# Weights, transposes and VectorE work moved to other slots in a fused cross-attention and feed-forward kernel

### What does this kernel compute?

```python
# cross-attention, added to x
h = rmsnorm(layernorm(x), norm_w)
q, k, v = h @ wq.T, ctx @ wk.T, ctx @ wv.T          # 16 heads of 32
attn = softmax(where(mask, q @ k.T / sqrt(32), -inf))  # nan -> 0
x = x + sigmoid(h @ wg.T) * ((attn @ v) @ wo.T)
# feed-forward, added to x
y = layernorm(x)
thought = layernorm(y)[:, -1, :] @ agg_w + agg_b       # last row of each batch
for _ in range(4):
    thought = thought + gelu(layernorm(thought) @ d1_w + d1_b) @ d2_w + d2_b
out = y + sigmoid(y @ gate_w + gate_b) * (thought @ bc_w + bc_b)
x = x + layernorm(out)
```

### What was edited?

The key weights are loaded before the branch, the first rows of x after it. The gate weights get a buffer of their own. The first group's rows are turned into four PSUM banks. The warm-up has 8 matmuls instead of 18. The splits of wq go to ScalarE (high) and stay on VectorE (low). The first group computes two value tiles and two gate chunks around its first scores. Elsewhere products and statistics move to other places in each engine's list, and two projections are cut in two.

```diff
-HEAT = 18
+HEAT = 8
...
+        wg_raw, _ = (o_arena[:, i * KD * D:(i + 1) * KD * D].rearrange("p (k n) -> p k n", k=KD) for i in range(2))
...
+        open_bank = [ps_tr, ps_pv, ps_pt[:, 0, :], ps_pt[:, 1, :]]
...
                 load_w("wv", stage[:, :, :])
+                load_w("wg", wg_raw)
                 load_x(GB, B - GB, x_rest_loaded)
-                sp.wait_ge(low_made["wq"], KD)
-                load_w("wg", a_raw)
...
-            for b in range(GB):
-                load_x(b, 1, x_first_loaded[b])
-            sp.dma_start(ident[:, :], a["ident"]).then_inc(ident_loaded, 16)
-            sp.dma_start(pick[:, :], a["pick"]).then_inc(pick_loaded, 16)
+            load_w("wk", wk)
 
             def attend(geo):
                 load_ctx(geo, 0)
-                load_w("wk", wk)
+                for b in range(GB):
+                    load_x(b, 1, x_first_loaded[b])
+                sp.dma_start(ident[:, :], a["ident"]).then_inc(ident_loaded, 16)
+                load_w("wq", a_raw)
                 sp.dma_start(vecs[:, :, :], a["vecs"]).then_inc(vecs_loaded, 16)
-                load_w("wq", a_raw)
+                sp.dma_start(pick[:, :], a["pick"]).then_inc(pick_loaded, 16)
...
-                project_k(tail, 0, 0)
-                turn_x(0, 0)
-                project_k(tail, 0, 1)
-                turn_x(0, 1)
-                turn_x(0, 2)
-                project_k(tail, 0, 2)
-                turn_x(0, 3)
+                for m in range(3):
+                    project_k(tail, 0, m)
+                turn_x(0, 0, open_bank[0])
+                turn_x(0, 1, open_bank[1])
                 project_k(tail, 0, 3)
+                turn_x(0, 2, open_bank[2])
+                turn_x(0, 3, open_bank[3])
...
                     if is_first(g):
                         batch_scores(g, 0)
                         project_v(tail, g, 0)
+                        project_v(tail, g, 1)
+                        batch_scores(g, 1)
+                        project_g(g, 0)
+                        turn_half(g, 0, 0)
+                        project_g(g, 1, 0, 8)
+                        turn_half(g, 0, 1)
+                        project_g(g, 1, 8)
+                        mix_batch(g, 0)
...
                         turn_half(g, b - 1, 0)
-                        project_v(tail, g, 2 * b - 1)
+                        project_v(tail, g, 2 * b - 1, 0, 8)
                         turn_half(g, b - 1, 1)
                         if not is_first(g):
                             turn_back(g - 1, 2 * b - 1)
+                        project_v(tail, g, 2 * b - 1, 8)
                         mix_batch(g, b - 1)
...
                         mix_batch(g, 3)
-                        project_k(tail, n, 3)
-                        turn_x(n, 3)
+                        project_k(tail, n, 3, 0, 2)
+                        turn_x(n, 3, ps_tr)
+                        project_k(tail, n, 3, 2)
...
-                    if last:
-                        for k in range(KD):
-                            split_high("fg", k, tail.v_tiles * NG)
...
+                        if last:
+                            keep_x2(0, 0)
+                            split_high("fg", 0, tail.v_tiles * NG)
+                            split_high("fg", 1)
+                        raise_half(g, 3, 1)
+                        keep_g(g, 1)
+                        keep_half(g, 2, 1)
+                        if last:
+                            keep_x2(0, 1)
+                            split_high("fg", 2)
+                            split_high("fg", 3)
...
-                    shift_half(g, 0, 0)
-                    shift_half(g, 0, 1)
                     if not is_first(g):
                         gate_output(g - 1, 0)
+                    shift_half(g, 0, 0)
+                    if not is_first(g):
                         gate_output(g - 1, 1)
+                    shift_half(g, 0, 1)
...
                     if not is_first(g):
                         gate_output(g - 1, 3)
+                        if not last:
+                            statistics(n, 0)
...
+                        if last:
                             statistics1(g - 1, 2 * b - 2)
                             statistics1(g - 1, 2 * b - 1)
+                        elif is_first(g):
+                            statistics(n, 2 * b - 2)
+                            statistics(n, 2 * b - 1)
+                        elif b == 1:
+                            statistics(n, 1)
+                            statistics(n, 2)
+                        else:
+                            statistics(n, 3)
+                        if not last and b == 2:
+                            variance(n)
...
-                    for b in range(GB):
-                        statistics(n, b)
-                    variance(n)
-                    keep_batch_low(g, 2)
                     normalise(n, 0)
                     normalise(n, 1)
+                    keep_batch_low(g, 2)
...
+                    if not is_first(g):
+                        for b in range(GB):
+                            statistics1(g - 1, b)
...
+                    rstd_of(g + 1)
                     divide_half(g, 3, 0)
                     divide_half(g, 3, 1)
                     if is_first(g):
                         for k in range(KD):
                             split_low("wo", k)
-                    if not last:
-                        rstd_of(g + 1)
-                        split_ctx_low(tail, g + 1, 0)
-                        split_ctx_low(tail, g + 1, 1)
+                    split_ctx_low(tail, g + 1, 0)
+                    split_ctx_low(tail, g + 1, 1)
+                    if not is_first(g):
+                        rstd1_of(g - 1)
```

More of the change, by code:

```diff
@@ L458, in project, with turn_x @@
                     mm_uses.append((kind, count))
-            def turn_x(n, b, after=None):
-                if b:
+            def turn_x(n, b, bank, after=None):
+                if b and bank is ps_tr:
                     pe.wait_ge(xt_kept, GB * n + b)
@@ L469, in turn_x @@
                 for k in range(KD):
-                    t = pe.transpose(ps_tr[:, k * L:(k + 1) * L], normed[:, b % 2, k * P:(k + 1) * P],
+                    t = pe.transpose(bank[:, k * L:(k + 1) * L], normed[:, b % 2, k * P:(k + 1) * P],
                                      ident[0:L, 0:L])
@@ L483, in ctx_cols, with project_k, project_v @@
                 return ctx_t[:, k * geo.lot_keys:(k + 1) * geo.lot_keys]
-            def project_k(geo, i, m):
+            def project_k(geo, i, m, first=0, last=None):
                 project("k", KD * i + m + 1, P, geo.lot_keys,
                         [(wk[:, k, m * P:(m + 1) * P], ctx_cols(geo, k)) for k in range(KD)],
-                        [(w_loaded["wk"], 16), (ctx_loaded, 16 * i + 16)])
-            def project_v(geo, i, c):
+                        [(w_loaded["wk"], 16), (ctx_loaded, 16 * i + 16)], first, last)
+            def project_v(geo, i, c, first=0, last=None):
                 _, rows = ctx_tile(geo, c)
@@ L497, in project_v @@
                 project("v", geo.v_tiles * i + c + 1, rows, D, mats,
-                        [(low_made["wv"], KD), (ctx_low_made, geo.v_tiles * i + c + 1)])
+                        [(low_made["wv"], KD), (ctx_low_made, geo.v_tiles * i + c + 1)], first, last)
             def project_o(g, m):
@@ L663, in body @@
                             project_o(g - 1, m)
-                    for b in (1, 2):
+                    for b in (2,) if is_first(g) else (1, 2):
                         batch_scores(g, b)
-                        if not (is_first(g) and b == 1):
-                            project_v(tail, g, 2 * b - 2)
+                        project_v(tail, g, 2 * b - 2)
                         if not is_first(g):
@@ L674, in body @@
                             turn_back(g - 1, 2 * b - 1)
+                        project_v(tail, g, 2 * b - 1, 8)
                         mix_batch(g, b - 1)
                     batch_scores(g, 3)
-                    project_g(g, 0)
-                    turn_half(g, 2, 0)
-                    if last:
[L680 to L692, removed]
+                    if is_first(g):
+                        project_g(g, 2)
+                        turn_half(g, 2, 0)
+                        project_g(g, 3, 0, 8)
+                        turn_half(g, 2, 1)
+                        project_g(g, 3, 8)
+                        mix_batch(g, 2)
+                    else:
+                        project_g(g, 0)
+                        turn_half(g, 2, 0)
+                        if last:
+                            pe.wait_ge(x1_ready, GB * g)
+                            turn_x2(0, 0)
+                        project_g(g, 1)
+                        turn_half(g, 2, 1)
+                        if last:
+                            turn_x2(0, 1)
+                        project_g(g, 2)
+                        mix_batch(g, 2)
+                        if last:
```

(144 more changed lines are left out.)

34 lines of the change are left out of this document (13 added, 21 removed).

### What did one profiled run look like?

The page is one execution under the profiler, slowest core; times in us unless marked ns, Lnnn a source line. Parts: engine busy times, 40 slices in busy tenths (PEclk is TensorE's granted clock), DMA queues, the critical chain, the costliest instruction groups (busy, mean ns, idle before and its releaser), DMA issues.

```text
span 453.7 us, 7985 instructions
## 1 busy us (share of the span) xinstructions
PE 377.6 (83%) x3036; PEld 289.3 (64%) x3036; DVE 257.4 (57%) x507; ACT 169.7 (37%) x360; POOL 131.4 (29%) x128
## 2 busy tenths in 40 slices
PE   2886699598899998899998989879988999995441
PEld 0475468468777877787876977769974544553220
DVE  2373966330589941469952188872266524315996
ACT  1143445433144433225434125454013112117993
POOL 1100333501134301023421023370025312124875
PEclk9998899989899999989999999999999999996555
DMA  6772004000001000000100000200877000010333
GB/s 231 263 190 58 0 1 159 2 0 1 1 1 31 36 2 1 0 0 0 65 0 0 0 1 1 94 0 2 339 287 311 0 1 1 0 38 0 93 90 108
DMA packets 6563, 27.36 MB, mean 60 GB/s; under 512 B 1159, under 2 KB 1287, under 8 KB 5247
## 3 DMA queue, kind: packets, MB, share of 16 engines
q1 hardware_dynamic: 6526, 26.90, 17.4%
HBM read 23.58 MB, written 3.28 MB: 59 GB/s over the span
## 4 chain that ended last, share of the span: by engine, by line
PE 64%; DVE 14%; ACT 8%; issue 6%; DMA 5%; POOL 2%; SPq 1%; ACTq 0%; DVEq 0%; POOLq 0%
PE ps_mm L455 38%; PE ps_heads L587 5%; PE ps_mm L783 4%; PE ps_heads L835 3%; PE ps_heads L811 3%; DMA a_arena<-in_wg 3%; ACT c_arena L1185 2%; DVE probs_t L1349 2%; DMA wkv_arena<-in_wk 2%; PE ps_pv L601 2%; ACT kv_arena L1194 2%; PE ps_heads L573 2%; DVE st L1387 1%; DVE kv_arena L1351 1%; PE ps_tr L470 1%
## 5 line engine op out<-in xcount | busy, mean ns | idle before, releaser
L1738 POOL TENSOR_TENSOR kv_arena<-kv_arena,probs_t 100x720 f32<-100x720 f32 x32 | 44.5, 1390 | 109.9 <-DVE probs_t L1364 108.8
L1349 DVE TENSOR_REDUCE probs_t<-ps_heads 100x8 f32<-100x720 f32 x32 | 28.9, 902 | 46.1 <-PE ps_heads L573 46.0
L991 ACT ACTIVATE kv_arena<-kv_arena 100x720 f32<-100x720 f32 x32 | 25.6, 800 | 71.1 <-DVE kv_arena L1351 71.1
L455 PE MATMUL ps_mm<-c_arena,wkv_arena 128*128 128x360 f32 x128 | 43.4, 484 | 1.0 <-DMA wkv_arena<-in_wk 1.0
L1706 POOL TENSOR_TENSOR ctx_l<-c_arena,ctx_h 128x360 fp32r<-128x360 f32 x16 | 14.2, 894 | 84.0 <-ACT ctx_h L969 84.0
L455 PEld LDWEIGHTS ps_mm<-c_arena,wkv_arena 128*128 128x128 f32 x128 | 24.1, 197 | 13.4 <-issue 1.7
L587 PE MATMUL ps_heads<-ident,kv_arena 100*90 100x100 f32 x256 | 27.6, 251 | 4.9 <-DVE kv_arena L1351 4.9
L587 PEld LDWEIGHTS ps_heads<-ident,kv_arena 100*90 100x90 f32 x256 | 24.2, 124 | 9.9 <-POOL kv_arena L1738 3.7
L1351 DVE TENSOR_TENSOR kv_arena<-ps_heads,probs_t 100x720 f32<-100x720 f32 x32 | 29.0, 908 | 1.1
L932 ACT ACTIVATE t_arena<-ps_mm,half_gate_b 128x400 f32<-128x400 f32 x16 | 9.5, 592 | 53.0 <-PE ps_mm L455 30.4
L1000 ACT ACTIVATE kv_arena<-ps_heads 90x800 f32<-90x800 f32 x32 | 26.7, 833 | 6.4 <-PE ps_heads L587 5.4
(11 more groups left out here) (184 smaller groups left out, 887.8 us busy)
## 6 DMA issues: line engine op xcount, KB each, us to landing
w_arena<-in_d SPq DMA_DIRECT2D x1, 4096.0 KB, 12.6
kv_arena<-in_d SPq DMA_DIRECT2D x1, 4096.0 KB, 14.9
out<-kv_arena SPq DMA_DIRECT2D x16, 200.0 KB
c_arena<-in_ctx_tail SPq DMA_DIRECT2D x4, 720.0 KB, 5.4
x<-in_x SPq DMA_DIRECT2D x1, 2400.0 KB
wkv_arena<-in_wk SPq DMA_DIRECT2D x1, 1024.0 KB, 10.4
a_arena<-in_wq SPq DMA_DIRECT2D x1, 1024.0 KB, 13.1
stage<-in_wv SPq DMA_DIRECT2D x1, 1024.0 KB, 14.3
```

Of the source, the lines that this page charges most:

```text
L455: mm = pe.matmul(bank[0:rows, 0:cols], lhs, rhs, start=(n == 0), stop=(n == len(mats) - 1))
L991: act.activation(w, w, ACT.Exp, scale=SCALE).then_inc(raised, 1)
L1349: dve.tensor_reduce(mx, heads, AX_X, ALU.max).then_inc(maxed, 1)
L1738: pool.tensor_tensor(w, w, inv, ALU.mult).then_inc(divided, 1)
```

### What were the times without the change?

| | before |
|---|---|
| median of 3 runs | 456.5 us (456.04 to 459.79) |
| profiled execution | 455.55 us, span 453.7 us |
| PE busy | 377.6 us, 83% |
| DVE busy | 257.4 us, 57% |
| ACT busy | 169.7 us, 37% |
| POOL busy | 131.4 us, 29% |
| chain that ended last | PE 64%, DVE 14%, ACT 8%, issue 6%, DMA 5% |
| key weights, issue to landing | 10.4 us |
| gate weights (wg), issue to landing | 11.4 us |

### What was expected?

TensorE was taken to bound the four attention groups; 2.5 + 4 (opening) + 8 (first group) + 8 (later groups) + 1.5 (fg splits) = 24 us off 456.5 gave 432.5 us, range 425 to 442.

### Did it help?

Run time went down by 7.7%.

The changed kernel takes 422.2 us (median of 4 runs, 420.6 to 424.4) where the kernel before takes 456.75 us: ratio 0.923, 95% interval 0.918 to 0.929. That is 34.5 us less; 24 us were forecast. The profiled execution of the changed kernel was the longest of its four (424.39 us, span 422.6 us), so the two traces differ by 31.1 us.

The account below looks back on a forecast made before the run.

Parts of the forecast that it names:

- idle time and clock are all that can be removed, and no matmul work: Four attention groups: TensorE, busy 83% of the span, loses only idle stretches and the lowered clock behind them.
- 11 us at most become 8: Later groups: 5.7 + 2.6 + 3 = 11 us at most; new waits from VectorE's work leave 8 us.
- The term for the gated output chunk: Later groups: gating ahead of the softmax shift removes 1.9 us in each of three; clock behind it 1.5 us, twice.
- 9.5 us stood for all three later groups: Two middle groups and last: 8 us for the later groups and 1.5 for the feed-forward gate's splits.
- the first group gives 8 us: First group: 3.5 us wait for turned probabilities filled, 4.6 us wait for normalised rows gone; with slow clock, 8 us.
- the opening gives 2.5 + 4 = 6.5 us: Opening: query projections near 27 us instead of 29.4, 2.5 us; gate weights in time through their own buffer, 4 us.
- the strongest rival: Late x leaves TensorE cold after shorter warm-up, VectorE's softmax chain paces each batch: 457 us; within 1% had 0.05.
- spreading the splits of the feed-forward gate's weights (fg) gives 1.5 us: Splits of fg, counted with the later groups: spreading them may give 1.5 us.
- the thought steps and the output only shift: Thought steps and output, after the attention groups: they only shift, a forecast difference of 0 us.

### Why it was faster, and by more than forecast

The kernel became 34.5 us faster (456.75 to 422.2 us) because TensorE, which paces the four attention groups, waits less in them and so loses less of its clock. In the middle groups it is busy 64.74 of 64.80 us, where it was busy 66.52 of 71.16 us. Over the four groups the traces differ by 28.1 us: 21.4 us of idle time and 6.8 us of busy time with the same matmuls. The forecast was 24 us (432.5 us, range 425 to 442), the right way and too little. By the traces the first group gave 5.1 us more than its share of the forecast and the three later groups 5.5 us more, while the opening gave 2.5 us less and the end took 1.0 us more. The other 3.4 us are the difference between the two medians (34.5 us) and the two profiled executions (31.1 us).

**That idle time and clock are all that can be removed, and no matmul work.** Right. The first group has 544 matmuls in both traces, with 11.5 us of idle time before and 2.4 after, and 61.25 us of busy time before and 57.25 after. The Trainium skill, "Perfetto Trace Analysis", section "Optimization Strategies", says to optimize the engines that block the critical path when the matmul engine sits idle behind them. The trace agrees that the gain lay in these waits. It came from the order of the other engines' work, not from less of it: VectorE's busy time rose from 257.4 to 265.8 us.

**That VectorE, with some 10 us of work per batch, would give part of the later groups' gain back, so that 11 us at most become 8.** This step failed, in two ways. First, VectorE gives nothing back in the middle groups: TensorE's list of waits there is empty in the changed kernel. With VectorE's statistics put back into the slots of before, each middle group grew by 0.7 us only, from 64.8 to 65.4 or 65.5 us. The reading behind the step was that VectorE is as busy as TensorE. It holds inside a batch (9.3 us against 9.8 in a stretch of 10.4 us of the kernel before), but not over a middle group (43.1 us against 66.5 of 71.2), and even inside the batches of the middle groups the changed kernel's TensorE never waits for it. Second, the 11 us were no upper bound. They left out the waits of 0.6 us ahead of each mixing of the values. In the kernel before, from 115 to 332 us and then from 45 to 115 us:

```profile
PE ps_pv L601 <- ACT kv_arena L1000: 3.4, 6, 0.6
```

```profile
PE ps_pv L601 <- ACT kv_arena L1000: 2.0, 2, 1.0
PE ps_mm L455 <- DVE x_l L1252: 1.3, 1, 1.3
```

With the second value tiles and the last key chunk projected in one piece again, each middle group grew by 2.35 us, 1.15 us of them these waits. The term for the gated output chunk was right: its wait with the clock behind it was forecast at 5.7 + 3 us over three groups, and 8.8 us came back when the gating was put back behind the softmax shifts (431.35 us in all), though the clock fell in one middle group and the last, not in both middle groups. In a middle group 1.9 us for the gated chunk, 1.3 for the low part of the rows (x_l), 1.15 for the mixings and 0.3 for probabilities went, and 1.8 us of busy time with them. So the middle groups alone gave 12.8 us, 6.4 each, where 9.5 us stood for all three later groups.

**That the first group gives 8 us.** It gave 13.1; this term was mis-sized. The forecast summed the two largest waits, 4.6 us for the next group's normalised rows and 3.5 us for the first turned probabilities, and named the slow clock behind them, but 4.6 + 3.5 is already 8.1, so the clock stood at nothing. The two waits were real: with VectorE's statistics put back the group was 3.5 us longer, and with TensorE's and ScalarE's order in it put back again 3.5 us, each with a query projection that happened to be 1.2 to 1.4 us faster beside it. Left out were 2.0 us ahead of the mixings, 1.3 us ahead of the next queries, and 4.0 us of clock, which is the whole difference in busy time.

**That the opening gives 2.5 + 4 = 6.5 us.** It gave 4.0. The queries did start at 26.2 us instead of 29.4, and the wait for the last query copy fell from 4.2 to 0.7 us, so both terms held. But the new order has TensorE wait 2.8 us for the last turned row ahead of the queries, and the granted clock fell to 0.50, the lower level of 1.2 GHz, from 26 to 32 us. The first 48 matmuls of the projection took 11.79 us. With 12 matmuls on zeros put into that wait the clock stayed at 1.00, 2.4 GHz, and they took 9.00 us (420.1 us in all, against 422.2; the intervals of the two overlap). The Trainium skill, "TensorE: Matmul & The Clock Gate", section "Part 1: The HAM clock gate", says that the clock stands at 1.2 GHz when TensorE has been idle and at 2.4 GHz when it has been kept busy; the trace agrees, with these two levels on either side of the wait. VectorE was busy through the whole wait, and had four low parts of the query weights to make ahead of and between the last two rows, three of them in one piece of the chain:

```profile
22.48 1.99 DVE wq_l L1301 x3
```

No run moved them. The rows also came late: the first was normalised at 18.7 us, 4.6 us later than before, where 3 us were forecast. So half of the strongest rival came true, that the late rows of x would leave TensorE cold in the opening, but not right behind the shorter warm-up (the first 24 key matmuls took 7.28 us there, at the full clock). Its other half, that VectorE paces the batches, did not. That the gate weights have to come early is shown: with their load put back behind the query weights' splits, the first scores waited 9.9 us and the kernel took 431.4 us. How much of the 4.0 us is theirs is not, as the load landed later in that run than in the kernel before.

**That spreading the splits of the feed-forward gate's weights (fg) gives 1.5 us and the last group otherwise gains like the others.** The last group gained 2.2 us in all. The 1.8 us wait for the gated chunk went, but TensorE still waits 2.2 us for rows of the next layer norm (1.5 and 1.3 us before) and 1.4 us for probabilities (0.9 before), and its busy time grew by 0.8 us, with a granted clock of 0.66 from 270 to 274 us, right behind the 2.2 us wait. Here the chain does run through VectorE. Its longest piece on VectorE is one normalisation of 100x512 that took 3.75 us, while GpSimd made low parts of fg and one division beside it:

```profile
265.91 3.75 DVE normed L1436
...
271.45 0.93 PE ps_tr L627 x4
```

```profile
265.50 1.39 POOL L1784 TENSOR_TENSOR kv_arena<-kv_arena,probs_t 100x720 f32<-100x720 f32 x1 [0.16 <-DVE probs_t L1396]
266.86 2.52 POOL L1759 TENSOR_TENSOR fg_l<-stage,fg_h 128x512 fp32r<-128x512 f32 x2
```

In the kernel before, the same operation took 1.27 us at this place:

```profile
300.75 1.27 DVE normed L1404
```

So the spread splits may have cost here what they were to give. No run put them back alone, and what they and the statistics, which stayed inside the batches of this group, each do there was not separated.

**That the thought steps and the output only shift.** Right. They take 1.0 us more in the changed kernel's trace (125.6 us against 124.6), but 124.0 to 124.8 us in the traces of the six kernels that vary the changed one, which have the same code there. The 1.0 us belongs to that execution.

### What carries over to other kernels?

Sum every wait of the pacing engine in a stage, the short repeated ones too, and price the lowered clock behind a pause as a term of its own, from two rows with the same matmuls. Before taking something off a gain because a second engine is as busy, look whether the first ever waits for it: in the middle groups here it never did, though VectorE was busy nearly as long inside a batch. When an order is changed, look for the new wait it makes, and if nothing can fill it with work, filling it with matmuls on zeros may still pay (420.1 us against 422.2 here, with overlapping intervals).

### What did the hardware show that was not expected?

The same wait has two prices. With the gating put back, TensorE waited 1.9 us at the same place in both middle groups; in one its busy time was 64.66 us, in the next 66.21 us at a mean granted clock of 0.97. With waits of 1.3 and 0.6 us in their place, none lowered it (64.66 and 64.67 us).

The query projection behind the 2.8 us wait took 11.79, 10.54, 10.55, 11.76 and 10.43 us in five kernels that are the same up to there: from 26 to 32 us the granted clock was 0.50 in the first and 0.76 in the last. So up to 1.4 us of the difference between two profiled executions comes from the clock in this place.

A load of 1 MB (the gate weights) took 11.4 us to land in the kernel before, 12.5 us in the changed kernel, 13.8 us with it at the same place in the run that filled TensorE's wait, and 18.2 us when it was issued late again.

VectorE's normalisation of 100x512 took 0.54 us in most places, but 3.75 us in the last group, and 6.52 us in the first, from 72.3 us on, where GpSimd made the four low parts of the output weights beside it (4.95 us, from 73.5 us on). With the statistics and roots put back, the normalisations of the first group started only when these four splits were done, and none took over 0.55 us. In the first group the longer normalisations make up 5.9 of the 8.4 us by which VectorE's busy time rose; TensorE's longest wait there for rows was 1.0 us. That GpSimd's work beside it is the reason is argued from these overlaps; no run varied it alone.
